# A state-space block and a ternary feed-forward block: operands laid out ahead of the launch, B projected in four column groups, and a changed last pass

**Profile.** The page is one execution under the profiler, slowest core; times in us unless marked ns, Lnnn a source line. Parts: engine busy times, 40 slices in busy tenths (PEclk is TensorE's granted clock), DMA queues, the critical chain, the costliest instruction groups (busy, mean ns, idle before and its releaser), DMA issues.

```text
span 2675.3 us, 49754 instructions
## 1 busy us (share of the span) xinstructions
PE 2518.2 (94%) x13747; PEld 2125.1 (79%) x13747; DVE 2199.0 (82%) x3804; ACT 2221.5 (83%) x4185; POOL 1988.4 (74%) x2185
## 2 busy tenths in 40 slices
PE   6778999999999999999999999999999999999986
PEld 5657888888878888888888888888888888887775
DVE  5999888897979889798897979889797988978631
ACT  5778889897988989898898989989898997989643
POOL 3667878778877877887787878878787887888632
PEclk8889999999999999999999999999999999999998
DMA  7542323333342333333233333323333333333232
GB/s 231 164 139 68 130 81 129 100 123 109 107 139 76 127 100 119 117 111 122 87 126 101 123 116 100 124 95 131 95 119 125 100 111 108 123 100 111 98 123 87
DMA packets 111130, 307.47 MB, mean 115 GB/s; under 512 B 12932, under 2 KB 34744, under 8 KB 110776
## 3 DMA queue, kind: packets, MB, share of 16 engines
q1 hardware_dynamic: 110776, 303.45, 34.3%
HBM read 274.57 MB, written 20.45 MB: 110 GB/s over the span
## 4 chain that ended last, share of the span: by engine, by line
PE 47%; DVE 20%; ACT 15%; issue 14%; POOL 3%; DVEq 1%; ACTq 0%; SPq 0%; POOLq 0%; DMA 0%
PE bank L1105 28%; DVE h L1371 10%; PE ysum L1138 7%; ACT decay L892 4%; PE bank L1092 3%; PE bank L1018 3%; PE bank L1069 2%; ACT L737 2%; DVE raw_a L1322 2%; PE bank L1044 2%; DVE bank L1255 1%; POOL drive L670 1%; PE bank L1030 1%; PE bank L1118 1%; DVE u L1255 1%
## 5 line engine op out<-in xcount | busy, mean ns | idle before, releaser
L1371 DVE TENSOR_TENSOR_SCAN h<-decay,state,drive 128x256 f32<-128x256 f32 x2048 | 1379.7, 731 | 185.0 <-ACT decay L892 143.9
L670 POOL TENSOR_TENSOR drive<-b_all,du 128x512 f32<-128x512 f32 x1024 | 1305.4, 1286 | 288.5 <-DVE h L1371 281.6
L892 ACT ACTIVATE decay<-delta,a_neg 128x256 f32<-128x256 f32 x2048 | 877.1, 468 | 114.2 <-DVE h L1371 81.4
L1138 PE MATMUL ysum<-ident,h 128*128 128x128 f32 x4096 | 528.4, 276 | 35.0 <-DVE h L1371 18.1
L1138 PEld LDWEIGHTS ysum<-ident,h 128*128 128x128 f32 x4096 | 476.7, 143 | 84.7 <-issue 23.4
L1105 PE MATMUL bank<-b_hi,ring 128*128 128x512 f32 x1024 | 414.5, 405 | 19.6 <-POOL b_lo L630 12.3
L630 POOL TENSOR_TENSOR a_lo<-raw_a,a_hi 128x1024 fp32r<-128x1024 f32 x128 | 305.4, 2387 | 162.8 <-ACT a_hi L858 146.0
L1105 PE MATMUL bank<-a_hi,ring 128*128 128x512 f32 x1024 | 408.0, 398 | 10.8 <-DVE u L1255 9.9
L1105 PE MATMUL bank<-b_lo,ring 128*128 128x512 f32 x1024 | 402.9, 393 | 0.0
L1105 PE MATMUL bank<-a_lo,ring 128*128 128x512 f32 x1024 | 400.7, 391 | 0.0
L1092 PE MATMUL bank<-fx,ring 128*128 128x512 f32 x1024 | 283.3, 412 | 15.9 <-DVEq L1312 6.2
(11 more groups left out here) (105 smaller groups left out, 3462.1 us busy)
## 6 DMA issues: line engine op xcount, KB each, us to landing
ring<-w_scratch SPq DMA_DIRECT2D x320, 512.0 KB, 3.3
b_all<-b_scratch SPq DMA_DIRECT2D x128, 512.0 KB, 5.3
ring<-w_scratch SPq DMA_DIRECT2D x64, 256.0 KB, 2.7
w_scratch<-kept SPq DMA_DIRECT2D x40, 256.0 KB, 4.5
x_tok<-in_L_attn_x SPq DMA_DIRECT2D x32, 256.0 KB, 4.7
stage<-in_L_ffn_h_w SPq DMA_DIRECT2D x16, 512.0 KB, 4.2
xr_old<-xr_new SPq DMA_DIRECT2D x16, 512.0 KB, 6.2
out<-xr_old SPq DMA_DIRECT2D x32, 256.0 KB, 2.3
```

The lines of the kernel that those rows point to most:

```text
L670: nc.gpsimd.tensor_tensor(drive[:, j % PAIRS], b_all[:, st:st + 2, :], du[:, g:g + 1, :].broadcast_to([P, 2, T]), ALU.mult).then_inc(drive ...
L892: nc.scalar.activation(decay[decay_slot(t)][:, k], delta[:, g, :], ACT.Exp, scale=a_neg[:, g, st:st + 1]).then_inc(decay_done, 1)
L1138: mm = nc.tensor.matmul(ysum[:, g % 2, c, :], h[:, i % HS, k, c * P:(c + 1) * P], ident[:], start=(i % 8 == 0 and k == 0 and c == 0), stop ...
L1371: nc.vector.tensor_tensor_scan(h[:, i % HS, 2 * second + k, :], decay[decay_slot(t)][:, k], drive[:, j % PAIRS, k, :], state[:, b, g, st:s ...
```

**Old kernel.**

| | us |
|---|---|
| median of 3 runs | 2674.36 (2671.99 to 2679.16) |
| the profiled execution, its own time | 2677.14 |
| its span in the trace | 2675.3 |
| TensorE busy | 2518.2 (94%) |
| VectorE busy | 2199.0 (82%) |
| ScalarE busy | 2221.5 (83%) |
| GpSimd busy | 1988.4 (74%) |
| chain that ended last: PE, DVE, ACT, issue | 47%, 20%, 15%, 14% |

**Computes.**

```python
# attention part: a selective state-space layer, x is (2, 4096, 256), 512 inner channels, 16 states
xz = x @ W_in + b_in; xh, z = split(xz)
xh = silu(causal_conv4(xh) + conv_b)
B  = (xh @ W_x + b_x)[..., 16:]
delta = softplus(xh @ W_dt + b_dt)
h_t = exp(delta_t * A) * h_(t-1) + delta_t * B_t * xh_t          # scan over 4096 tokens
y = h.sum(states) + xh * D
x = layernorm(x + (y * silu(z)) @ W_out + b_out)
# feed-forward part: weights w are whole numbers times a scale s for each output
g = silu((x @ w1.T) * s1) * ((x @ w2.T) * s2)
g = gelu((g @ h1.T) * s_h1)
g = gelu((g @ h2.T) * s_h2)
x = layernorm(x + (g @ w3.T) * s3)
```

**Patch.**

1. Ahead of the launch the inputs are laid out as the kernel reads them (one array for each kind of weight, one array for all vectors by channel, x a second time with channels on partitions). `xT` is loaded by a DMA for each tile; TensorE's transposes of x and ScalarE's copies of them are gone.
2. The weights are copied to the scratch by DMA, DRAM to DRAM. In place of rounding and comparing, VectorE puts all weights into one tile by bitwise OR and looks at the low 12 bits at the end. The branch stays in TensorE's program only.
3. The projection that gives B (16 rows by 256 tokens) is done in four column groups: four matmuls of 32 columns of weights (16 of them zeros) by 64 tokens each, at `tile_position` 0, 32, 64 and 96; its result is 128x64 in place of 16x256, and is stored to the scratch by four DMAs.
4. In the last tile's last layer the second GELU runs in two parts of two blocks, VectorE makes the last low part, two of the last four normalizations move to VectorE, and the two stores wait each for their own half.

```diff
 def project_b(e, b):
-    for k in range(G):
-        mm = nc.tensor.matmul(dst[:NS, 0:T], w_b[:, k, :], u[:, b, k, :], start=(k == 0), stop=(k == G - 1))
+    for k in range(G):
+        for c in range(4):
+            mm = nc.tensor.matmul(dst[2 * NS * c:2 * NS * (c + 1), 0:T // 4], w_b[:, k, :],
+                                  u[:, b, k, c * T // 4:(c + 1) * T // 4],
+                                  start=(k == 0), stop=(k == G - 1),
+                                  tile_position=(0, 2 * NS * c), skip_group_check=True)
 def take_b(e, b):
-    nc.scalar.activation(b_rows[:], src[:NS, 0:T], ACT.Identity, bias=b_b[:])
+    nc.scalar.activation(b_rows[:], src[:, 0:T // 4], ACT.Identity, bias=b_b[:])
-                                sp.dma_start(b_scratch, b_rows[:]).then_inc(b_stored, 16)
+                            for c in range(4):
+                                sp.dma_start(b_scratch[:, c * T // 4:(c + 1) * T // 4],
+                                             b_rows[2 * NS * c:2 * NS * c + NS, :]).then_inc(b_stored, 16)

-                def turn_x(e, b):
-                    pe.wait_ge(x_loaded[b], 16 * e + 16)
-                    dst = claim(e, ("XT", b))
-                    for k in range(KM):
-                        for c in range(TB):
-                            mm = nc.tensor.transpose(dst[:, k * T + c * P:k * T + (c + 1) * P],
-                                                     x_tok[:, b, c, k * P:(k + 1) * P], ident[:])
-                    mm.then_inc(full[BANK["XT", b]], 1)
-            def turn_x(e, b):
-                src = wait_full(act, e, ("XT", b))
-                nc.scalar.copy(xT[:], pairs(src[:])).then_inc(freed[BANK["XT", b]], 1)
+            def load_xT(e, b):
+                sp.dma_start(xT[:], ins["x_t"][b, bass.ds(e * P, P), :].rearrange("p (k t) -> p k t", k=KM)
+                             ).then_inc(xT_loaded, 16)

-            def turn_weights(t):          # TensorE, 44 times: four transposes
-            def keep_turn(t):             # ScalarE, 44 times: rounded to fp32r
-            def compare_turn(t):          # VectorE, 44 times
-                nc.vector.scalar_tensor_tensor(junk[:, t % 2, :], bank[ONCE[t + 1][1]][:], 0.0,
-                                               kept[:, t % KEPT, :].bitcast(F32), ALU.add, ALU.not_equal,
-                                               accum_out=differ[:, t:t + 1]).then_inc(freed[ONCE[t + 1][1]], 1)
+CHECK_AT = (-29, -29, -25, -25, -25, -25, -24, -24, -24, -24, 6, 8, 10, 12, 14, 16, 18, 20, 22, 24, 26, 28)
+            def put_bits(i):              # VectorE, 22 times, 128x1024 int32
+                dve.wait_ge(staged[i % STAGES], 16 * (i // STAGES + 1))
+                nc.vector.tensor_tensor(bits[:], bits[:], stage[:, i % STAGES, :], ALU.bitwise_or).then_inc(bits_put, 1)
+            def copy_chunk(c):            # 24 times, DRAM to DRAM
+                src = ins["w_ffn"][c] if c < CHUNKS - 4 else ins["w3"][c - CHUNKS + 4]
+                sp.dma_start(w_scratch[c][:, 0:chunk_width(c)], src).then_inc(w_copied, 16)

 def take_xh(e, b, second):
+                if isinstance(n, int) and n == 0 and second:
+                    act.preload_act_table_set(SILU)

+            def curve_pairs(e):           # the last tile's layer 2, blocks 4 to 7
+                o0 = CURVED[-1][0]
+                for k in range(2):
+                    part = range(o0 + 2 * k, o0 + 2 * k + 2)
+                    wait_all_freed(act, e, [("H2", o) for o in part])
+                    both = raw_a[:, part[0]:part[0] + 2, :]
+                    nc.scalar.activation(both, both, ACT.Gelu).then_inc(curved[1], 1)
+                    act.wait_ge(curved[1], len(CURVED) * e + len(CURVED) + k)
+                    for o in part:
+                        nc.scalar.copy(a_hi[:, o, :], raw_a[:, o, :]).then_inc(high[2], 1)
+                act.preload_act_table_set(EXP_LN)
 def take_out(e):
+                if is_last(e):
+                    dve.wait_ge(high[2], KH * e + KH)
+                    nc.vector.tensor_tensor(a_lo[:, KH - 2:, :], raw_a[:, KH - 2:, :], a_hi[:, KH - 2:, :].bitcast(F32),
+                                            ALU.subtract).then_inc(low_last, 1)
+            dve.wait_ge(rs_ready2, LAST + 1)          # VectorE, at the very end
+            for c in range(TB):
+                nc.vector.tensor_scalar(xr_old[:, 1, c], xr_old[:, 1, c], rs2[:, 3, TB + c:TB + c + 1],
+                                        rs2[:, 4, TB + c:TB + c + 1], ALU.mult, ALU.add).then_inc(o_last, 1)
```

More of the change, by code:

```diff
@@ L130, with checked, reload @@
 LOOP = (OVER + 1, LAST + 1 + FIRST)
[L136 to L143, removed]
+ONCE = [(COUNT_AT[1], COUNT_BANK)]
+def checked(p, t, lag):
+    return [i for i, at in enumerate(CHECK_AT) if isinstance(p, int) and at + lag == PERIOD * p + t]
+def reload(p, t):
+    return [i for i, at in enumerate(RELOAD_AT) if isinstance(p, int) and at == PERIOD * p + t]
 def is_count(p, t, which):
     return isinstance(p, int) and COUNT_AT[which] == PERIOD * p + t
-A_AT = ACT_AT["SILU_U", 0] - 1
+A_AT = -29
 USES = sorted(BANK, key=lambda key: (PE_AT[key] % PERIOD, list(PE_AT).index(key)))
@@ L206, in build @@
 def build(nc, ins, out):
-    m_in = {k[len("L0_attn_"):]: v for k, v in ins.items() if "attn" in k}
-    f_in = {k[len("L0_ffn_"):]: v for k, v in ins.items() if "ffn" in k}
-    x = m_in["x"]
+    x = ins["x"]
     NBATCH, SEQ, DM = x.shape
[L211 to L214, removed]
+    DI, H = G * P, KH * P
+    assert (NBATCH, SEQ, DM) == (2, (LAST + 1) * T, KM * P)
+    assert tuple(ins["w_ffn"].shape) == (CHUNKS - 4, P, H) and tuple(ins["w3"].shape) == (4, P, W)
     b_scratch = nc.dram_tensor("b_scratch", (NS, T), F32).ap()
[L217 to L229, removed]
+    w_scratch = nc.dram_tensor("w_scratch", (CHUNKS, P, H), F32).ap()
+    PIECES = CHUNKS - 2
+    STAGES = 10
+    assert PIECES == len(CHECK_AT) == STAGES + len(RELOAD_AT)
     ctx = ExitStack()
@@ L240, in build @@
         w_dt = sb("w_dt", [P, G, DI])
-        w_b = sb("w_b", [P, G, NS])
+        w_b = sb("w_b", [P, G, 2 * NS])
         w_out = sb("w_out", [P, G, DM])
[L243 to L246, removed]
+        vec = sb("vec", [P, sum(n for _, n in VECTORS)])
+        b_b = sb("b_b", [P, 1])
         b_out = sb("b_out", [P, DM])
@@ L257, in build @@
         ones = sb("ones", [P, 1])
-        differ = sb("differ", [P, TURNS])
         differ_all = sb("differ_all", [P, 1])
-        at = [sum(n for _, n in ROWS[:i]) for i in range(len(ROWS) + 1)]
-        b_in, conv_b, b_dt, d_skip, s1, s2, s_h1, s_h2 = [vec[:, at[i]:at[i + 1]] for i in range(len(ROWS))]
+        at = [sum(n for _, n in VECTORS[:i]) for i in range(len(VECTORS) + 1)]
+        b_in, conv_b, b_dt, d_skip, s1, s2, s_h1, s_h2, conv_w, a_log = [
+            vec[:, at[i]:at[i + 1]] for i in range(len(VECTORS))]
+        conv_w = conv_w.rearrange("p (g t) -> p g t", g=G)
+        a_log = a_log.rearrange("p (g n) -> p g n", g=G)
         with ExitStack() as prep:
-            stage = sb("stage", [P, STAGES, H], F32, prep)
-            kept = sb("kept", [P, KEPT, W], F32R, prep)
-            junk = sb("junk", [P, 2, W], F32, prep)
+            stage = sb("stage", [P, STAGES, H], mybir.dt.int32, prep)
+            bits = sb("bits", [P, H], mybir.dt.int32, prep)
+            dropped = sb("dropped", [P, H], F32, prep)
         with ExitStack() as plain:
@@ L319, in build @@
         staged = [sem(f"staged{i}") for i in range(STAGES)]
-        rounded = sem("rounded")
-        kept_stored = [sem(f"kept_stored{i}") for i in range(KEPT)]
+        bits_ready = sem("bits_ready")
+        bits_put = sem("bits_put")
+        masked = sem("masked")
+        w_copied = sem("w_copied")
         counted = sem("counted")
         flag_ready = sem("flag_ready")
-        exact_stored = sem("exact_stored")
         a_exp = sem("a_exp")
@@ L467, in is_first, with is_last @@
             return isinstance(n, int) and n <= 0
+        def is_last(e):
+            return isinstance(e, int) and e == LAST
         @block.sync
         def _(sp):
[L471 to L476, removed]
@@ L505, in _ @@
-            for i in range(STAGES):
-                load_piece(i)
-            sp.dma_start(w_out[:], m_in["W_out"].rearrange("(k p) n -> p k n", p=P)).then_inc(late_in, 16)
-            sp.dma_start(b_out[:], m_in["b_out"].rearrange("(o n) -> o n", o=1).broadcast_to([P, DM])
-                         ).then_inc(late_in, 16)
-            sp.dma_start(s3[:], f_in["w3_s"].rearrange("(o n) -> o n", o=1).broadcast_to([P, DM])).then_inc(late_in, 16)
-            def program(exact, begin):
-                def load_chunk(at):
-                    wide = chunk_width(at)
-                    sp.dma_start(ring[:, at % SLOTS, 0:wide].bitcast(F32), w_scratch[exact][at][:, 0:wide]
-                                 ).then_inc(w_loaded[at % SLOTS], 16)
-                def refill(e, chunk):
-                    at = chunk + SLOTS
```

(223 more changed lines are left out.)

137 lines of the change are left out of this document (54 added, 83 removed), and 13 rows, old and new, of tables (BANK, PE_AT, TURN_AT).

**Predicted.** The prediction took TensorE to bound the steady periods (334 to 2500 us) and VectorE 67 to 134 us. Gains of 15 + 15 + 14 + 1 + 5 = 50 us, 45 kept, gave 2629 us, range 2604 to 2656.

**Effect.** The kernel now needs 0.64% more time.

| | before | after |
|---|---|---|
| median, us | 2675.23 (2671.99 to 2679.16) | 2693.26 (2689.95 to 2695.89) |
| span of the profiled execution, us | 2675.3 | 2694.1 |
| PE, DVE, ACT, POOL busy, us | 2518, 2199, 2222, 1988 | 2464, 2212, 2182, 1995 |

The changed kernel is slower: ratio 1.0064, 95% interval 1.0049 to 1.008. TensorE has 54 us less to do and the kernel takes 18 us more.

A forecast was written before the change was run, and what follows sets the result against it.

The forecast's parts named there:

- The steady periods: Periods with TensorE as the limit: 15 us from dropping the transposes and 15 us from the B projection.
- the transposes of x: Steady periods: 19.7 us of TensorE matmuls and ScalarE's 32 copies (0.58 us each) go, counted as 15 us.
- B in four column groups: Steady periods: B projection falls from 1.9 to about 0.9 us a use if groups overlap, ScalarE's eviction halves; 15 us.
- The rival: B projection: 1024 small matmuls run one by one, about 158 us instead of 60, ending near 2737 us; slower had 0.06.
- The first period: VectorE's comparisons become ORs, 27 us against 13; ScalarE's rounding and 176 transposes go too: 14 us gained.
- the start: Kernel start: SiLU's table comes early, but ten ORs wait for loads ahead of softplus; 1 us gained.
- The ORs: First period, VectorE: 22 ORs of twice the width replace 44 comparisons, 12 after the first scan, perhaps 1.1 us each.
- softplus: Start: ten ORs waiting for their loads stand ahead of it, within the 1 us counted for the start.
- The end: Last part: GELU of 1.93 us halves, VectorE makes the last low part, the last norms are shared; 5 us gained.
- everything that could turn the sign: Whole kernel: the chance of a slower result, 0.06, against 0.91 for faster and 0.03 for no change.

**Why the prediction was wrong.**

**The main cause.** The middle periods of the program are a loop. TensorE's instructions are brought in by transfers of 16.4 KB, a block each, while it runs. The kernel became slower because the change moved the first instruction of the loop, in TensorE's instruction stream, to just ahead of the end of such a block. After each jump back TensorE runs 7 records (three and a half fp32 matmuls), stops for some 4.3 us until the next block is there, and then works at the lower clock (granted clock 0.50 over the 5 us looked at). That costs 6.1 us for each of 11 jumps, 67 us, while everything else in the change gained 48 us; the 19 us between the two are the slowdown. The cause is shown both ways: with 100 semaphore increments put ahead of TensorE's work, which only shift the loop, the changed kernel took 2637.6 us in place of 2693.3; with 130 of them the old kernel took 2760.3 us in place of 2676.1 and showed the same stop behind the same seventh record. With 90 increments the old kernel took 2688.3 us, 8.3 us of the difference being the increments, and had at most short stops (0.5 to 1.6 us), so it is the position and not the increments that does it.

**The failed step.** The forecast, 2629 us, was a sum of 50 us gained, reduced to 45. It counted the work of engines and took for granted that the rest of the loop runs as before. It had no term for the supply of instructions, put it at nothing without a reason, and the runs showed 67 us there. The trace of before had the place on show: 11 waits "issue" of TensorE, 16.7 us, at the head of the loop. Those were short, and left the clock at 1.00, with some 147 instructions left in the block by count. Any edit that changes the number of TensorE's instructions ahead of the loop, and this one removed 126 of them by count, moves that reserve, here from 147 over the block's end to 17.

**The steady periods: right in the sum, but for the stop.** 15 us for the transposes of x and 15 us for B in four column groups were forecast. Without the stop the eleven looped periods are 21.1 us shorter than before (1731.2 to 1710.1), the three unrolled ones 6.7 us: 28 us for 30. The split was off a little. With the projection of B put back as it was, these 14 periods were some 18 us longer (1.25 us a period in the loop), so the column groups gave more than their 15 us (20 to 24 us over the whole run, by marks or by medians), and some 10 us are left for the transposes, which no run tested alone. The four groups do overlap, more than was thought: 32 records take 0.65 us a use, where 0.9 us was forecast and 1.90 us was before.

**The rival: wrong.** The forecast named as its strongest counter-case that the 1024 small records of the B projection run one after the other, each behind its weight load, 158 us. They are 21.4 us busy. The slowdown came by another way.

**The first period and the start: right in the sum, by luck.** 14 us and 1 us were forecast; the first group of 48 `ring` matmuls, the mark of a period, came 13.6 us earlier (269.81 to 256.24 us). But the first step of the scan, before and then after, shows where they came from:

```profile
42.19 1.39 DVE L1371 TENSOR_TENSOR_SCAN h<-decay,state,drive 128x256 f32<-128x256 f32 x2
```

```profile
36.14 5.24 DVE L1334 TENSOR_TENSOR_SCAN h<-decay,state,drive 128x256 f32<-128x256 f32 x8 [2.80 <-POOL drive L637]
```

The start gave 6.0 us where 1 us was forecast, and the stretch behind it 7.5 us where 14 us was. Two misses in opposite directions make the sum. With the projection of B put back the mark came at 258.56 us, so 2.3 us of the 13.6 are the column groups'. The ORs cost 1.31 us each on average, not 1.1, and the ten early ones did not hold up softplus, as had been feared: they filled a time in which VectorE had been idle.

**The end: right.** 5 us were forecast. From the start of the last GELU to the end of the span it was 23.2 us before (2652.10 to 2675.3) and is 17.6 us now (2676.50 to 2694.1), 5.6 us less.

**The sum without the stop.** 13.6 (start to the first mark) + 4.4 (two unrolled periods) + 21.1 (eleven looped ones) + 2.3 (the last unrolled one) + 6.6 (the end) = 48 us, so about 2627 us, two below the forecast. This kernel was not run by itself; the run with 100 increments, 2637.6 us, less the 11.5 us that they cost at the start, gives 2626 us. The range was too narrow because it covered only the sizes of the terms and gave 0.06 to everything that could turn the sign.

**What stays open.** Why half of TensorE's gain from the column groups is lost wasn't tested. Nor was the question what sets the time between the first and the second block after a jump, 4.1 to 7.0 us in the two kernels, or why the first wait behind a jump is longer too with the loop near a block's end (2.6 us on average in the old kernel with 130 increments, 1.5 us without).

**What to carry to other kernels.**

In a kernel with a hardware loop, look at the "issue" waits at the loop's head, and at the instruction queue's packets, before and after every edit. A stop in the middle of a group of equal instructions, once for each iteration, was here the sign of a loop's head lying too near a block's end. Shifting the loop with instructions of no effect cured it, at 0.16 us for each of the 100 used; fewer of them, a place where the engine is idle anyway, or another order of the unrolled part may do as well; none of these was tried. Judge an edit of such a kernel only with the loop's head well ahead of a block's end, since the position alone was worth 67 us here, more than the whole change.

**What the runs showed of the hardware.**

- After a jump back the transfer of TensorE's second instruction block started about 5 us after that of the first (at the jump shown, changed kernel 5.5 us, kernel before 5 us; 4.1 to 7.0 us over all jumps of the two). With some 17 instructions left, by count, TensorE stopped for 4.3 us; with some 57 for 0.5 to 1.6 us at five of eleven jumps; with 97 and more not a second time.
- The Trainium skill, "Runtime: NRT & Kernel Launch", section "Instruction fetch mechanics", calls the cost of crossing a block's end mostly hidden. In the unrolled parts the trace of the changed kernel agrees: all 22 "issue" waits in the list of TensorE's waits stand at the loop's head. Just behind a jump back it cost 6.1 us here, and the measurement decides.
- In the changed kernel two stops of 1.04 and 4.27 us, with 0.98 us of work between them, were followed by 5 us at a granted clock of 0.50, which is 1.2 GHz; in the kernel before a stop of 1.33 us left it at 1.00.
- Four column groups of fp32 matmuls (128x32 weights, 64 columns) took 0.65 us for 32 records, 20 ns for each, against 1.90 us for 8 records of 256 columns.
- A semaphore increment in TensorE's stream cost 0.16 us (the first matmul waited 16.4 us behind 100 of them and 20.8 us behind 130).
